# First stage of a fused attention and mixing kernel: early keys stacked four heads at a time, work moved between GpSimd, VectorE and ScalarE

**Profiler page.** One profiled execution on the slowest core, in us unless ns is written; L12 is line 12 of the kernel. 1 busy time (PEld: TensorE's weight loads), 2 busy tenths in 40 slices (PEclk: granted clock), 3 DMA queues, 4 the chain that ended last, 5 costly groups with the idle time before them and its releaser, 6 DMA issues. The chain is left out here.

```text
span 719.8 us, 19094 instructions
## 1 busy us (share of the span) xinstructions
PE 679.7 (94%) x7859; PEld 266.7 (37%) x7862; DVE 666.7 (93%) x776; ACT 626.4 (87%) x1160; POOL 257.7 (36%) x630
## 2 busy tenths in 40 slices
PE   7679899999999999999999999999999999998876
PEld 4443233333333333333333333333333333345655
DVE  7799799999999999999999999999999999885477
ACT  5549799999999999999999999999999999965345
POOL 7858747677114211411141114111421141221331
PEclk9999999999999999999999999999999999999999
DMA  4001212000000000000000000000000000000002
GB/s 128 9 16 31 45 38 52 17 16 17 16 17 17 16 16 16 17 16 16 17 17 16 17 16 17 17 16 16 17 16 16 17 17 8 9 2 1 1 1 59
DMA packets 50246, 14.93 MB, mean 21 GB/s; under 512 B 45680, under 2 KB 49904, under 8 KB 50160
## 3 DMA queue, kind: packets, MB, share of 16 engines
q1 hardware_dynamic: 50160, 13.72, 8.7%
HBM read 2.29 MB, written 1.05 MB: 5 GB/s over the span
## 5 line engine op out<-in xcount | busy, mean ns | idle before, releaser
L1340 DVE TENSOR_REDUCE mpart<-ps 128x2 f32<-128x1024 f32 x512 | 581.7, 1214 | 15.9 <-PE ps L912 15.7
L706 ACT ACTIVATE probs<-ps 128x512 f32<-128x512 f32 x1024 | 554.3, 595 | 27.9 <-PE ps L977 12.6
L927 PE MATMUL ps<-probs,vt 128*32 128x256 f32 x4096 | 327.6, 392 | 2.2 <-ACT kn_raw L695 2.1
L977 PE MATMUL ps<-qb,kb 64*128 64x256 bf16 x2048 | 204.9, 276 | 7.0 <-DMA qb<-qn_raw 5.1
L912 PE MATMUL ps<-kb,qa 64*128 64x512 bf16 x1024 | 196.4, 381 | 5.9 <-ACT kb L622 3.4
L977 PEld LDWEIGHTS ps<-qb,kb 64*128 64x128 bf16 x2048 | 60.0, 94 | 220.0 <-ACT probs L706 191.5
L927 PEld LDWEIGHTS ps<-probs,vt 128*32 128x32 f32 x4096 | 80.9, 108 | 148.1 <-issue 75.9
L496 POOL TENSOR_SCALAR negm<-mpart 128x8 f32<-128x8 f32 x32 | 7.9, 246 | 264.3 <-DVE mpart L1340 264.3
L912 PEld LDWEIGHTS ps<-kb,qa 64*128 64x128 bf16 x1024 | 50.2, 94 | 30.7 <-ACT kb L622 3.9
L489 POOL TENSOR_TENSOR excess<-mpart,negm 128x8 f32<-128x8 f32 x96 | 19.5, 204 | 90.4 <-DVE mpart L1340 85.1
L539 POOL TENSOR_TENSOR rsum<-first_raw,negone 128x32 f32<-128x32 f32 x7 | 38.2, 5458 | 0.0
(11 more groups left out here) (126 smaller groups left out, 388.4 us busy)
## 6 DMA issues: line engine op xcount, KB each, us to landing
x<-x_dram SPq DMA_DIRECT2D x4, 256.0 KB, 6.0
qb<-qn_raw SPq DMA_TRANSPOSE x64, 2.4
out_dram<-x SPq DMA_DIRECT2D x4, 256.0 KB, 2.3
qa<-qn_raw SPq DMA_TRANSPOSE x62, 2.4
w<-w_dram SPq DMA_DIRECT2D x1, 641.0 KB, 7.4
kb<-kn_raw SPq DMA_TRANSPOSE x32, 2.4
w<-w_dram SPq DMA_DIRECT2D x1, 384.0 KB, 5.3
kc<-k_dram SPq DMA_DIRECT2D x1, 192.0 KB, 2.8
```

Of the source, the lines that this page charges most:

```text
L706: act.activation(probs[:, j % PROBS, :], ps[:, bank(key), :], ACT.Exp, scale=SCALE).then_inc(ring_used, 1)
L927: last = pe.matmul(ps[32 * h:32 * h + 32, B_OUT, cols], vt[:, 2 * s + half, HQ * quad_of(n) + h, :], probs[:, j % PROBS, half * QW:(half + ...
L977: last = pe.matmul(ps[:, bank(key), half * QW:(half + 1) * QW], kb[rows, 2 * quad_of(n) + h // 2, tile * P:(tile + 1) * P], qb[rows, n % 2 ...
L1340: dve.tensor_reduce(mpart[:, n % 2, t, 2 * pr:2 * pr + 2, j], ps[:, B_PAIR + 2 * pr:B_PAIR + 2 * pr + 2, :], AX.X, ALU.max).then_inc(pair_ ...
```

**Timings so far.**

| what | value |
|---|---|
| median of three runs | 723.85 us |
| the profiled execution: its own time, its span | 721.71 us, 719.8 us |
| TensorE busy | 679.7 us (94%) |
| VectorE busy | 666.7 us (93%) |
| ScalarE busy | 626.4 us (87%) |
| GpSimd busy | 257.7 us (36%) |

**Computes.**

```python
x = x + attn_a(layernorm(x))      # the stage that the change touches
x = x + ffn(layernorm(x))
x = x + attn_b(layernorm(x))      # linear attention
x = x + ffn(layernorm(x))

def attn_a(x):                    # x: 1 x 2048 x 128
    qkv = x @ qkv_w.T + qkv_b
    q, k, v = ...                 # 16 heads of 8
    q, k = rope(q), rope(k)
    attn = softmax(q @ k^T * 8 ** -0.5)
    return (attn @ v) @ proj_w.T + proj_b
```

**Patch.** GpSimd stacks blocks 1 to 3 of the early keys in two passes of four heads instead of one of eight; the last second pass comes after `put_max(0)`. GpSimd also normalizes block 2, which ScalarE did, and stacks heads 0 to 7 of the queries of tiles 2 and 3 (`stack_q` with `tiles`), which VectorE did; VectorE keeps tiles 0 and 1. The fourth root (`root(3)`, the inverse deviation of block 3) is behind the first pass of block 1. VectorE zeroes its half of the value tiles in two parts, and takes the statistics of block 3 behind its stacking. TensorE turns block 3 later, has fewer filler products, and its first sums wait for the values by block. ScalarE's order follows.

```diff
 # GpSimd
+            root(0)
             pads(qn_raw).then_inc(pads_s, 1)
-            root(0)
...
-            for q in range(1, CHUNKS):
-                root(q)
+            root(1)
+            root(2)
+            pool.wait_ge(rstd_s, 3)
+            pool.wait_ge(xn_s, 2)
+            pool.wait_ge(xt_s, 1)
+            for t in range(TPC):
+                ins = pool.tensor_scalar(xn[:, 0, t, :], x[:, 2 * TPC + t, :], mv[:, 2, t, 0:1],
+                                         rstd[:, 2, t:t + 1], ALU.subtract, ALU.mult)
+            ins.then_inc(xn_s, 1)
...
-            for i in range(1, CHUNKS):
-                stack_early_k(i)
+            stack_early_k(1, (0, HQ), split_s)
+            root(3)
+            for i in range(2, CHUNKS):
+                stack_early_k(i, (0, HQ), split_s)
+            for i in range(1, CHUNKS - 1):
+                stack_early_k(i, (HQ, EARLY_HEADS), split4_s)
...
-            add_value_bias(0)
             pool.wait_ge(q_split, 1)
             put_max(0)
-            for i in range(1, CHUNKS):
+            stack_early_k(CHUNKS - 1, (HQ, EARLY_HEADS), split4_s)
+            add_value_bias(0)
+            add_value_bias(1)
+            stack_q(0, (0, EARLY_HEADS), (UT, TPC))
+            for i in range(2, CHUNKS):
                 add_value_bias(i)
-            pool.wait_ge(split_s, CHUNKS)
+            pool.wait_ge(split4_s, CHUNKS - 1)
             stack_other_k(0)
             stack_other_k(1)
             put_max(1)
 # VectorE
-            dve.memset(vt[:, 0:NT // 2, :, :], 0.0).then_inc(zeros_s, 1)
+            dve.memset(vt[:, 0:NT // 4, :, :], 0.0)
...
-            for i in range(CHUNKS):
-                take_x(i)
-                if i == 0:
-                    ln_apply(0, 0)
+            take_x(0)
+            dve.memset(vt[:, NT // 4:NT // 2, :, :], 0.0).then_inc(zeros_s, 1)
+            ln_apply(0, 0)
+            dve.wait_ge(k_s, 16)
+            dve.tensor_copy(identb[:, :], ident).then_inc(identb_s, 1)
+            take_x(1)
+            take_x(2)
             stack_first_k()
             stack_first_q()
+            take_x(CHUNKS - 1)
 # ScalarE, the first stage's order
-            apply_norm(2)
             store_k(1)
+            first_four(0)
             first_ht(2)
-            repeats(0)
+            first_keys(0)
+            first_queries()
             store_k(2)
-            first_keys(0)
+            first_four(1)
+            first_keys(1)
...
 # TensorE
-            keep_busy(30)
+            keep_busy(24)
...
+                if n == 0 and half == 0:
+
+                    pe.wait_ge(values_s, s // UT + 1)
...
                 if s == 0:
+                    first_keys(1)
+                elif s == 2:
                     first_turn(CHUNKS - 1)
-                    keep_busy(3, B_V)
                     qkv(CHUNKS - 1, 0)
```

More of the change, by code:

```diff
@@ L259, in build @@
         q_taken, v_taken = sem("q_taken"), sem("v_taken")
-        split_s = sem("early_k_split")
+        split_s, split4_s = sem("early_k_split"), sem("second_four_k_split")
         late_split = sem("other_k_split")
-        dups_s = sem("k_repeated")
+        dups_s, dups4_s = sem("k_repeated"), sem("second_four_k_repeated")
         q_split = sem("q_split")
@@ L347, in queries_split @@
             def queries_split(n):
-                return chunk_of(n) + 2 if n >= QUADS else 1
+                return chunk_of(n) + 3 if n >= QUADS else 1 + half_of(n)
             sp.wait_ge(q_split, 1)
@@ L413, in _, with rotate @@
                 pool.memset(sides[:, :, b, :, 16 * b + D:16 * b + D + 1], 1.0)
-            for q in range(1, CHUNKS):
-                root(q)
-            def rotate(z, i, m, heads, add_bias=True):
+            root(1)
[7 more added lines that the diff above has]
+            ins.then_inc(xn_s, 1)
+            def rotate(z, i, m, heads, add_bias=True, tiles=(0, TPC)):
+                a, b = tiles
+                z = z[:, a:b]
                 cols = slice(heads[0] * D, heads[1] * D)
@@ L423, in rotate @@
                     bias = wcol("qkv_b", m * C + heads[0] * D, m * C + heads[1] * D)
-                    link(pool.tensor_tensor(z, z, bias.unsqueeze(1).broadcast_to([P, TPC, nh * D]), ALU.add))
+                    link(pool.tensor_tensor(z, z, bias.unsqueeze(1).broadcast_to([P, b - a, nh * D]), ALU.add))
                 v = z.rearrange("p t (g j two) -> p t g j two", g=nh, two=2)
                 e, od = v[:, :, :, :, 0], v[:, :, :, :, 1]
-                m = qtmp[:, :, cols].rearrange("p t (two g j) -> p t g j two", two=2, g=nh)
+                m = qtmp[:, a:b, cols].rearrange("p t (two g j) -> p t g j two", two=2, g=nh)
                 m0, m1 = m[:, :, :, :, 0], m[:, :, :, :, 1]
-                tt = slice(i * TPC, (i + 1) * TPC)
-                cs = cos[:, tt, :].unsqueeze(2).broadcast_to([P, TPC, nh, D // 2])
-                sn = sin[:, tt, :].unsqueeze(2).broadcast_to([P, TPC, nh, D // 2])
+                tt = slice(i * TPC + a, i * TPC + b)
+                cs = cos[:, tt, :].unsqueeze(2).broadcast_to([P, b - a, nh, D // 2])
+                sn = sin[:, tt, :].unsqueeze(2).broadcast_to([P, b - a, nh, D // 2])
                 pool.tensor_tensor(m0, od, sn, ALU.mult)
@@ L450, in split, with stack_q, stack_early_k @@
                 return pool.tensor_tensor(to_[:, :, hs, third_slot:third_slot + D], z, part, ALU.subtract)
-            def stack_q(i, heads=(0, H)):
+            def stack_q(i, heads=(0, H), tiles=(0, TPC)):
+                a, b = tiles
                 pool.wait_ge(q_taken, i + 1)
-                rotate(qraw[:, i], i, 0, heads)
-                split(qraw[:, i], qn[:, i * TPC:(i + 1) * TPC], heads, (0, 8, S_C), (16, 24),
+                rotate(qraw[:, i], i, 0, heads, tiles=tiles)
+                split(qraw[:, i, a:b], qn[:, i * TPC + a:i * TPC + b], heads, (0, 8, S_C), (16, 24),
                       S_C + 8).then_inc(q_split, 1)
-            def stack_early_k(i):
+            def stack_early_k(i, heads, done):
                 pool.wait_ge(k_taken, i + 1)
-                rotate(kraw[:, i], i, 1, (0, EARLY_HEADS))
-                pool.wait_ge(split_s, i)
-                split(kraw[:, i], kn[:, i * TPC:(i + 1) * TPC], (0, EARLY_HEADS), (0,), (8,), S_C).then_inc(split_s, 1)
+                rotate(kraw[:, i], i, 1, heads)
+                if i > 1 or done is split_s:
+                    pool.wait_ge(done, i if done is split_s else i - 1)
+                split(kraw[:, i], kn[:, i * TPC:(i + 1) * TPC], heads, (0,), (8,), S_C).then_inc(done, 1)
             def stack_other_k(i):
@@ L609, in store_v, with repeats, first_four, second_four @@
                 ins.then_inc(v_taken, 1)
-            def repeats(i):
-                act.wait_ge(split_s, i + 1)
+            def repeats(i, heads, done):
                 t = slice(i * TPC, (i + 1) * TPC)
-                k = kn[:, t, 0:EARLY_HEADS, :]
+                k = kn[:, t, heads[0]:heads[1], :]
                 for to, of in ((16, 0), (24, 8), (S_C + 8, 0)):
                     last = act.activation(k[:, :, :, to:to + D], k[:, :, :, of:of + D], ACT.Copy)
-                last.then_inc(dups_s, 1)
+                last.then_inc(done, 1)
+            def first_four(i):
+                act.wait_ge(split_s, i + 1)
+                repeats(i, (0, HQ if i > 0 else EARLY_HEADS), dups_s)
+            def second_four(i):
+                act.wait_ge(split4_s, i)
+                repeats(i, (HQ, EARLY_HEADS), dups4_s)
             def keys_of(bank, g, i):
@@ L640, in _ @@
             first_ht(1)
-            apply_norm(2)
             store_k(1)
+            first_four(0)
             first_ht(2)
-            repeats(0)
+            first_keys(0)
+            first_queries()
             store_k(2)
-            first_keys(0)
+            first_four(1)
+            first_keys(1)
+            apply_norm(3)
+            first_ht(3)
             store_v(0)
[L648 to L651, removed]
+            first_four(2)
             store_k(3)
[L653 to L658, removed]
+            first_keys(2)
+            store_q(1)
+            first_four(3)
+            first_keys(3)
+            store_v(1)
             def next_keys(i):
@@ L663, in next_keys @@
                 keys_of(bank(key), *key[1:]).then_inc(ring_used, 1)
+            second_four(1)
+            store_q(2)
             next_keys(0)
-            store_v(1)
+            store_v(2)
+            store_q(3)
             next_keys(1)
[L668 to L671, removed]
+            second_four(2)
+            store_v(3)
+            next_keys(2)
+            second_four(3)
+            next_keys(3)
             def store_beside(key):
@@ L819, in _ @@
             pe.wait_ge(filler_s, 1)
-            keep_busy(30)
+            keep_busy(24)
             pe.wait_ge(k_s, 16)
-            pe.wait_ge(identb_s, 1)
             def turn_xn(q, bank=B_OUT, free=None):
@@ L862, in first_keys @@
                     pe.wait_ge(pads_s, 1)
```

(70 more changed lines are left out.)

**Forecast.** GpSimd's way to the end of stack_other_k(1) was taken as the bound: 14.5 us more work, less idle waits of 3.28 and 3.30 us and about 1 us earlier start, leaves 6 to 7 us, so 730.0 us (726.0 to 733.5).

**Outcome.** The kernel now needs 1.7% more time.

The changed kernel takes 735.63 us, the median of four runs (734.71 to 736.41), against 723.74 us for the kernel before on the same chip (median of four). The ratio is 1.017, with a 95% interval of 1.0152 to 1.0189: 11.9 us slower.

A forecast was written before the change was run, and what follows sets the result against it.

The forecast's parts named there:

- What bounds the kernel there: Before unit 1's scores: GpSimd's reaching the end of stack_other_k(1) decides; starting unit 0 earlier only ends in TensorE's wait.
- the 10 us foretold: Ahead of unit 1's scores: TensorE's wait for qb, 3.17 us before, was to grow past 10 us.
- GpSimd's added work, 14.5 us: Ahead of stack_other_k(1)'s end: key half passes about 7.5 us more, two query tiles 5, block 2's normalization for root(3) 2.
- The first stage's gain of 3 us: At the front: less query stacking and later block 3 statistics bring first maxima and unit 0's scores about 3 us earlier.
- The earlier start of 1 us: In GpSimd's work ahead of stack_other_k(1)'s end: about 1 us of earlier start, set against the added work.
- The idle 6.6 us: GpSimd's idle waits for maxima, 3.28 and 3.30 us, which the added work was to fill.
- the 6.9 us to which the prediction's terms add up: At unit 1: some 6 to 7 us by which qb and everything behind it was to come later.
- The other side: GpSimd's half passes cost hardly more than half: about 7 us added, covered, 721 us; chance of over 0.3% faster 0.07.

**Why the prediction was right in its direction and wrong in its size.**

The main cause of the 11.9 us: unit 1's scores need a DMA that stands in the queue behind eight transposes of other keys, and GpSimd finishes stacking those keys 12.7 us later (78.63 instead of 65.93 us). Of these, 10.6 us are work that now stands behind the maximum of unit 0 (a second key pass of 4.21 us, two query tiles of 4.91, a value bias of 1.66, less a wait of 0.18), and 2.1 us come from that maximum being put in later (49.65 instead of 47.53 us). The scores themselves start 11.9 us later, as the DMA took 0.8 us less. With 5.0 us of GpSimd work left out behind that point (the value bias of twelve heads) and nothing else touched, unit 1's queries were issued 4.9 us earlier and the kernel's ratio to the kernel before fell from 1.017 (1.0152 to 1.0189) to 1.0104 (1.0071 to 1.0137).

- **What bounds the kernel there: right.** The prediction put it on GpSimd's way to the end of the second block of other keys, and said that starting unit 0 earlier would end in TensorE's wait. The wait grew from 3.17 to 10.69 us, past the 10 us foretold, but that it did is luck: unit 1's queries came 12.7 us later and not 6 to 7, which lengthens the wait, and unit 0's scores started 2.8 us later and not 3 us earlier (56.90 against 54.09 us), which shortens it. In all eight profiles the queries' DMA was issued 5.1 to 5.2 us behind GpSimd's end.
- **GpSimd's added work, 14.5 us: right, but for the price of the normalization (below).** It came to 14.1 us. Half passes (a block's keys for four heads instead of eight) were put at 4.2 us each; they took 4.2 to 4.4, and six of them 7.3 us more than three whole ones (7.5 predicted). The two query tiles took 4.9 us (5), the moved root 1.9 us (2). The linear reading of three operation sizes held: 64 elements took 0.30 us, as predicted.
- **The first stage's gain of 3 us, for the first maxima and for unit 0's scores: wrong.** The queries were stacked 2.9 us earlier, but the first maximum started at 24.18 instead of 23.98 us, and unit 0's maxima ended at 46.38 instead of 45.97 us. TensorE runs its program in order, and ahead of the queries it had to turn block 2, which came 1.7 us later (18.50 against 16.81 us), since GpSimd took 3.43 us to normalize it where ScalarE took 1.64. The products of block 0's values, now between the queries and the first maxima, took 2.02 us at the lower clock (1.11 before). With ScalarE normalizing block 2 again the first maximum started at 21.94 us; with filler products added that kept TensorE's granted clock at full from 18.5 to 33 us, at 22.50 us; the queries of unit 1 then came 1.6 and 2.6 us earlier. Unit 0's scores came later for a reason of their own: TensorE first turns the other half of block 3's keys, which GpSimd stacks only behind unit 0's maximum, up to 53.85 us.
- **The earlier start of 1 us, set against the work: wrong.** The normalization was taken to fit in the place of the moved root. It took 3.43 us, the root 1.9, and the first key pass started at 18.42 instead of 17.40 us: 1.0 us later and not 1 us earlier, 2 us in the sum.
- **The idle 6.6 us, taken as filled by the added work: wrong, and this is the step that failed.** GpSimd's two waits for maxima went, but a new wait of 4.34 us stood ahead of block 3's keys, so its idle time fell by 2.4 us and not by 6.6. Block 3 itself came late: its root stood behind a key pass, ScalarE normalized it from 25.86 us on, TensorE turned it at 29.17 us behind the third set of maxima, and its products took 2.08 us at the lower clock. From there on GpSimd was the later of the two chains: it read the last maxima 1.86 us after they had ended. By the order of the program the step had little ground, too: of the 14.1 us of added work only some 5.0 stand ahead of unit 0's maximum, where the waits were, and 1.7 us of value bias moved from there to behind it, so that 3.3 us were left to fill them. Both waits could be filled only if the maxima came earlier, and the gain of 3 us that was to bring this did not come. The idle time (4.2 us) and the start (2 us), less 0.4 us of cheaper work, are the difference between the 6.9 us to which the prediction's terms add up and the 12.7 measured on GpSimd.
- **What the 4.34 us would give back: my next theory, and it fell.** Filling that wait with a key pass should have made the kernel 4.2 us faster. It took 737.14 us, a ratio of 1.0203 (1.0168 to 1.0239), since GpSimd then waited 1.52 and 3.59 us for unit 0's maxima. At most 1.9 us were to be had before these maxima stood in the way, and in that run they also ended 2.9 us later (49.26 against 46.38 us), with a granted clock of 0.50 instead of 0.91 from 33 to 38 us. Why the clock was lower there is open: another run, with this part of the program unchanged, also had 0.50.
- **The other side, half passes at half the price, 721 us:** the half passes cost 71 to 75% of a whole one (4.2 to 4.4 of 5.9 us), so it had no ground. Going back to whole passes of eight heads gave little all the same (ratio 1.014, 1.0102 to 1.0179): GpSimd saved 7.3 us and waited 9.2 us for maxima that had got later with the keys (they ended at 51.13 instead of 46.38 us).

The last unit's DMA came 13.5 us later in the profiled executions, 1.6 us more than unit 1's scores did. After the longer wait the granted clock was 0.54 for 4.89 us, against 0.55 for 3.77 us before the change, and this can account for some half a microsecond (an estimate); the rest was not followed up. The two profiled executions themselves took 721.71 and 735.38 us, 13.7 us apart where the medians are 11.9 apart.

**What to carry to other kernels.**

Splitting work so that its first half is ready sooner pays only if the engine that consumes it does start sooner; here the split cost GpSimd 7.3 us, as half the elements cost about three quarters of the time (0.30 us for 64, 0.41 for 128), and the maxima that it was to bring forward ended 0.4 us later than before the change. Before work is moved onto a less busy engine, ask which of its results another queue waits for in order: GpSimd was busy for 36% of the span, and yet the end of its key stacking, at 78.63 us, set when unit 1's scores could start. Find the point where two chains meet, and count only what stands behind it in full.

**What the runs showed of the hardware.**

- **GpSimd's operation with two per-partition scalars is slow.** The normalization, one input of 128x128 float32 and two scalars, took 0.86 us each (3.43 for four), twice the 0.43 us that GpSimd's two-input subtraction of as many elements took in the key passes. VectorE's mean for the same normalization is 0.347 us before the change. The Trainium skill's page GPSIMD Engine Reference, section 4.1, calls GpSimd about twice as slow as VectorE for two inputs and about line-rate for one; here the one-input operation was 2.5 times slower than VectorE's, and the measurement decides.
- **VectorE's normalization slowed down beside GpSimd's zeroing.** The four operations on block 0 took 1.11 us before the change. After it they took 2.31 us, one of them 1.739 us, while GpSimd ran two memsets of 0.95 us, which the change had moved behind the first root, and two short ones (6.28 to 8.60 us in all):

```profile
6.94 2.31 DVE L1299 TENSOR_SCALAR xn<-x,mv,rstd 128x128 f32<-128x128 f32 x4
```

The Trainium skill's page SBUF — State Buffer, section "Who interferes with whom", says that VectorE in a two-port mode and GpSimd lock each other out of a shared port pair for whole instructions. The trace agrees in that the delay stands beside those memsets; no run took them apart. It cost the start what the earlier statistics had given: block 0 was normalized at 9.25 us, against 8.97 before.
- **The granted clock was worth over a microsecond on one group of products, in a stage with gaps.** The same sixteen products took 2.05 us in the changed kernel, with a granted clock of 0.91 from 33 to 38 us; 3.12 us, with 0.50, with the value bias of twelve heads left out, which stands later in the program and leaves it the same up to there; and 3.78 us, with 0.50, with two key passes in another order. So a difference of a microsecond in this stage can lie between two executions of the same program.
